# Loads of the next set in a deformable gather: from ScalarE's DMA queue to SyncE's, in another order and at another pace

## The chip, the cores and the metric

One core of a Trainium2 chip runs the kernel. The metric is the time on the device in microseconds. TensorE does the matrix products, VectorE, ScalarE and GpSimd the elementwise work, and SyncE here only issues transfers. ScalarE and GpSimd can issue transfers too. Sixteen DMA engines carry them all; each issuing engine has a queue of its own to them.

## The reference, cut to what matters

Four layers follow each other, each `x = x + layer(groupnorm(x))`: a selective scan, a mixture of experts, a bottleneck of three deformable resamplings with convolutions between, and a fixed linear map. The change touches the resampling alone, which runs three times, on 256, 64 and 64 channels of 8 images of 32 x 32 pixels:

```
off = conv3x3(x, ow) + ob                    # two offsets for each channel and pixel
py = clip(row + off_y, 0, H - 1);  px = clip(column + off_x, 0, W - 1)
out = v00*(1-wy)*(1-wx) + v01*(1-wy)*wx + v10*wy*(1-wx) + v11*wy*wx
```

where `v00` to `v11` are the four pixels of the same channel around `(py, px)`. So each output pixel is a weighted sum with a hat function of the row and one of the column.

## The kernel before, in words

`build_gather` is the resampling. It is called three times, tagged `g1`, `g2` and `g3` ("the three stages" below), for 16, 4 and 4 *sets* of 128 channels. The stages before it leave in device memory the pixels (`dense`), the coordinates of every channel (`coords`, columns and rows, each as two parts whose sum is exact) and the row coordinates once more (`whole`).

A set has two halves of 512 output pixels and 8 groups in each: 16 *quads*, so called since four blocks of four channels are done at once. 24 sets make 384 quads. Quad `q` is done in *turn* `q`, and every engine walks through the turns in an order written out by hand:

- SyncE sends the row coordinates of three of four channels to all partitions that need them, four transfers of 192 KB a quad (`send_rows`, L2004), into one of `SB = 8` buffers. It waits until VectorE has read that buffer's last quad, so it is 8 quads ahead. Once every 8 quads it stores a result (L2011).
- TensorE spreads coordinates to partitions with a matmul by a matrix of ones and zeros (`spread_step`, L2110): four for the columns of the next quad, one for the fourth channel's rows two quads ahead. It multiplies the pixels with the row weights (`rows_step`, L2125) and folds the products (`fold_step`, L2135).
- ScalarE takes the spread coordinates out of PSUM (L2050) and gives the hat's slope.
- VectorE does the same for the three sent channels (`relu`, L2076, "the clamp of the sent rows", for the quad two turns ahead) and multiplies row sums by column weights (`weigh`, L2087).
- GpSimd clamps the row weights (L2068).

Each set also needs twelve loads of its own, with two buffers: four *image loads* of 128 KB (L1970) into `img`, four *column loads* of 256 KB (L1976) and four *row parts* of 64 KB (L1981) into `coord`. A column load goes to 16 partitions and a row part to 16, an image load to 32. TensorE waits for all eight coordinate loads at a set's first spreading step (L2109), which for the row coordinate of quad 0 is two turns before the set begins, and for all four image loads at its first `rows_step`. `load_part` numbers them. For the first set SyncE issues them: columns, row parts, images, just behind the rows of quad 0. For every later set ScalarE issues two at the end of each of turns 1 to 6 of the set before, in the same order; the column loads wait for `rows_summed`, so that the buffers that they and the loads behind them overwrite are free.

Of the kernel before, what the change touches and what calls it, by code (L numbers as in the profile page):

```python
# [5 lines left out]
F32 = mybir.dt.float32  # L6
# [10 lines left out]
SIDE = 32  # L17
# [10 lines left out]
CM = 64  # L28
# [4 lines left out]
CROWS = 80  # L33
# [1904 lines left out]
def build_gather(nc, ps, consts, dense, coords, whole, gathered, sets, tag):  # L1938

    with ExitStack() as ctx:  # L1940
        st = Stage(nc, ctx, tag)
        sem = st.sem
        spread, fold, index = (consts[name] for name in ("spread", "fold", "index"))
        KB, VB, PB, SB = 3, 2, 2, 8
# [23 lines left out]
        def load_image(queue, wait, s, r):  # L1968
            mine = slice(r * SIDE, (r + 1) * SIDE)
            queue.dma_start(img[mine, s % 2].rearrange("p t q j -> p (t q j)"),  # L1970
                         dense[s, :, mine, :].rearrange("i q j -> i (q j)")).then_inc(sem(f"img_loaded{s % 2}"), 16)

        def load_columns(queue, wait, s, r):
            if s >= 2:
                wait.wait_ge(sem("rows_summed"), PER_SET * (s - 1))
            queue.dma_start(coord[16 * r:16 * (r + 1), s % 2].bitcast(F32),  # L1976
                         coords[s, 1, r * SIDE:(r + 1) * SIDE].rearrange("(t q) s n -> (q s) t n", t=4))\
              .then_inc(sem(f"coord_loaded{s % 2}"), 16)

        def load_rows(queue, wait, s, t):  # L1980
            queue.dma_start(coord[CM:CROWS, s % 2, t].bitcast(F32),  # L1981
                         coords[s, 0].rearrange("(r t q) s n -> t r q s n", r=4, t=4)[t, :, 0:2]
                         .rearrange("r q s n -> r (q s) n")).then_inc(sem(f"coord_loaded{s % 2}"), 16)

        def load_part(queue, wait, s, i):
            if i < 4:
                load_columns(queue, wait, s, i)
            elif i < 8:
                load_rows(queue, wait, s, i - 4)
            else:  # L1990
                load_image(queue, wait, s, i - 8)

        with nc.Block() as block:

            @block.sync
            def _(sp):
# [10 lines left out]

                def store(r):
# [4 lines left out]

                send_rows(0)
                for i in range(12):
                    load_part(nc.sync, sp, 0, i)
                for q in range(1, SB):
                    send_rows(q)
                for q in range(SB, Q):
                    send_rows(q)  # L2020
                    r, i = divmod(q - SB - 2, QUADS)
                    if i == 0 and r:
                        store(r - 1)
# [6 lines left out]
            def _(act):  # L2030
# [6 lines left out]
                for n in range(-2, Q):  # L2037
# [15 lines left out]
                    s, i = divmod(n - 1, PER_SET)  # L2053
                    if 0 <= i < 6 and 0 <= s < sets - 1:
# [591 lines left out]
```

## Time and profile before

| | |
|---|---|
| median of three runs | 4685.84 us (4676.03 to 4692.97) |
| the profiled execution's own time | 4685.84 us |
| its span, from first to last instruction | 4683.9 us |
| TensorE busy | 3856.3 us, 82% |
| VectorE busy | 3287.2 us, 70% |
| ScalarE busy | 1860.6 us, 40% |
| moved by the DMA engines | 624.12 MB |
| first send of rows in the first stage | 2559.3 us |
| last clamp of sent rows in the third stage | 4488.0 us |

The three stages lie in the second half of the span. A trace names each instruction by its line, and gives for an engine's idle time what ended it. "Time to landing" of a transfer is from its issue to the moment its semaphore tells of its arrival; where transfers share a semaphore, its steps are counted off in order of issue.

### The profile page before, as it was taken

To read this page: it belongs to the slowest core of one execution; us is meant where nothing else is said; L and a number is where in the kernel's file an instruction comes from. 1 tells how busy PE (TensorE), PEld (TensorE's weight loads), DVE (VectorE), ACT (ScalarE), POOL (GpSimd) and SP (SyncE) were. 2 spreads that over 40 slices of the span, in tenths; PEclk is the share of its full clock that TensorE was granted. 3 is DMA by queue.
4 is the path that set the end of the run, shared out by engine and by line. 5 is a ranking of instruction groups with operands and counts; after the bars stand their busy time and mean duration, and the time that the engine had idled before them with its cause. 6 is when DMAs were issued, how large, how long until landed. Compare 5 with 4: busy or idle time off the path is not lost. (4 is left out here: it accounts for less than half of the span.)

```text
span 4683.9 us, 75502 instructions
## 1 busy us (share of the span) xinstructions
PE 3856.3 (82%) x26950; PEld 1947.8 (42%) x26998; DVE 3287.2 (70%) x4277; ACT 1860.6 (40%) x3203; POOL 1704.8 (36%) x2099
## 2 busy tenths in 40 slices
PE   2888877888659997499995999999998669858976
PEld 2433433334158775377774233223332423332322
DVE  7687887787767676666663688778877558636854
ACT  1322222222025443100000688778877257516730
POOL 0122222222244235211210566656655346425620
PEclk6898989898659998699997899999999879987987
DMA  0000000000065456323334999999996599579922
GB/s 29 10 27 28 18 18 28 18 27 19 18 207 172 157 178 207 100 96 113 102 101 109 230 244 245 227 236 223 241 232 167 158 216 242 103 122 230 243 93 99
DMA packets 343951, 624.12 MB, mean 133 GB/s; under 512 B 177996, under 2 KB 230028, under 8 KB 337444
## 3 DMA queue, kind: packets, MB, share of 16 engines
q1 hardware_dynamic: 318868, 547.22, 44.3%
q10 hardware_dynamic: 12432, 38.55, 4.5%
q0 software_dynamic: 12288, 33.57, 2.2%
q8 instruction: 221, 3.62, 0.3%
q14 instruction: 142, 1.16, 0.1%
HBM read 463.71 MB, written 155.45 MB: 132 GB/s over the span
## 5 line engine op out<-in xcount | busy, mean ns | idle before, releaser
L2068 POOL TENSOR_SCALAR g_kw<-g_kw 128x512 f32<-128x512 f32 x1536 | 956.9, 647 | 708.1 <-ACT g_kw L2050 631.0
L2050 ACT ACTIVATE g_vw<-ps,l_index 128x512 f32<-128x512 f32 x1536 | 968.6, 684 | 303.6 <-PE ps L2110 303.3
L2087 DVE SCALAR_TENSOR_TENSOR g_prod<-g_vw,ps 128x1024 f32<-128x1024 f32 x768 | 903.1, 1217 | 246.0 <-PE ps L2125 245.7
L2110 PE MATMUL ps<-g_coord,l_spread 80*128 80x512 f32 x1920 | 683.6, 455 | 123.6 <-DMA g_coord<-coords 123.2
L2110 PEld LDWEIGHTS ps<-g_coord,l_spread 80*128 80x128 f32 x1920 | 315.9, 196 | 823.8 <-ACT g_vw L2050 639.8
L1926 PE MATMUL ps<-o_planes,o_w 128*128 128x512 f32 x2304 | 571.9, 410 | 30.0 <-DVE o_planes L1826 16.3
L2125 PE MATMUL ps<-g_kw,g_img 32*32 32x512 f32 x12288 | 470.2, 630 | 77.6 <-DVE g_prod L2087 41.2
L1926 PEld LDWEIGHTS ps<-o_planes,o_w 128*128 128x128 f32 x2304 | 442.0, 193 | 153.8 <-issue 16.3
L2076 DVE TENSOR_SCALAR g_kw<-g_rows,l_index 128x1536 f32<-128x1536 f32 x384 | 390.9, 1018 | 150.3 <-DMA g_rows<-whole 150.2
L2135 PE MATMUL ps<-g_prod,l_fold 128*32 128x512 f32 x3072 | 425.0, 624 | 5.7 <-DVE g_prod L2087 4.7
L750 PE MATMUL ps<-l_rows_p,l_sel 72*128 72x512 bf16 x768 | 275.1, 446 | 177.5 <-DVE l_seen L617 87.1
L426 POOL TENSOR_TENSOR l_acc<-l_acc,l_seen 128x1024 f32<-128x1024 f32 x112 | 263.2, 2350 | 423.3 <-DVE l_seen L617 423.3
L2050 ACT ACTIVATE g_kw<-ps,l_index 128x512 f32<-128x512 f32 x384 | 264.1, 688 | 265.5 <-PE ps L2110 248.2
L608 DVE TENSOR_TENSOR_SCAN l_states<-ps,l_dbx 128x1024 f32<-128x1024 f32 x128 | 293.2, 2291 | 23.9 <-PE ps L750 20.0
L1531 PE MATMUL ps<-l_w,l_xt 128*128 x894 | 242.2, 406 | 10.6 <-DVE l_xt L1356 8.7
L750 PEld LDWEIGHTS ps<-l_rows_p,l_sel 72*128 72x128 bf16 x768 | 70.1, 106 | 386.4 <-DVE l_seen L617 138.4
L666 PE MATMUL ps<-l_xn,l_in_w 128*128 128x512 f32 x384 | 217.0, 660 | 4.4 <-PEq L57 3.8
L1775 ACT ACTIVATE o_planes<-o_fresh 128x512 fp32r<-128x512 f32 x64 | 36.9, 625 | 456.5 <-DVE o_fresh L1819 456.2
L780 PE MATMUL ps<-l_backward,l_ssm_xt 128*128 128x512 bf16 x751 | 183.7, 407 | 30.0 <-DVE l_ssm_xt L630 29.0
L2125 PEld LDWEIGHTS ps<-g_kw,g_img 32*32 32x32 f32 x12288 | 107.7, 105 | 237.1 <-issue 187.3
L128 POOL TENSOR_TENSOR l_moments<-l_moments,l_minus_half 128x2 f32<-128x2 f32 x24 | 22.7, 944 | 493.0 <-DVE l_moments L97 402.1
L604 DVE TENSOR_TENSOR l_dbx<-ps,l_xp 128x1024 f32<-128x1024 f32 x128 | 155.6, 1215 | 54.6 <-PE ps L750 54.6
(312 smaller groups left out, 4943.4 us busy)
## 6 DMA issues: line engine op xcount, KB each, us to landing
g_rows<-whole SPq DMA_DIRECT2D x1536, 192.0 KB, 11.9
coords<-o_parts SPq DMA_DIRECT2D x32, 1024.0 KB, 3.9
l_x<-xcur SPq DMA_DIRECT2D x24, 1024.0 KB, 7.0
g_coord<-coords ACTq DMA_DIRECT2D x84, 256.0 KB
l_token<-taken SPq DMA_DIRECT2D x149, 128.0 KB
given<-l_y SPq DMA_DIRECT2D x149, 128.0 KB
coords<-o_parts SPq DMA_DIRECT2D x32, 512.0 KB, 5.6
gathered<-g_res SPq DMA_DIRECT2D x48, 256.0 KB, 20.9
```

What stands on the lines that cost most here:

```text
L426: ins = nc.gpsimd.tensor_tensor(acc[:, h, :], acc[:, h, :], seen[:, i % 2, :], ALU.add)
L608: nc.vector.tensor_tensor_scan(states[:, i % 2, :], ps[:, 0:2 * HALF], dbx[:, i % 2, :], 0.0, ALU.mult, ALU.add).then_inc(sem("da_used"), 1)
L750: ins = nc.tensor.matmul(ps[:, lo:lo + HALF], sel[:, q, :], rows_p[:, mine, h, j * HALF:(j + 1) * HALF], start=True, stop=True)
L1531: ins = nc.tensor.matmul(up(n), xt[:, n % 2, c, k, :], w13[:, a, k, bass.ds(expert[n], 1), :].rearrange("p e f -> p (e f)"), start=(k == 0 ...
L1926: ins = nc.tensor.matmul(bank(i, a), w[:, wi, k, c, a, z, :], planes[:, slot(m, a), xi, k, :, z:z + SIDE], start=(n == 0), stop=(n == len( ...
L2050: nc.scalar.activation(to, bank(a % RING), ACT.Relu, bias=index[:, 0:1]).then_inc(sem("ring_read"), 1)
L2068: nc.gpsimd.tensor_scalar(part, part, 1.0, 0.0, ALU.min, ALU.max).then_inc(sem("clamped"), 1)
L2076: nc.vector.tensor_scalar(kw[:, q % KB, 1:4, :].rearrange("p c n -> p (c n)"), rows[:, q % SB].rearrange("p c n -> p (c n)"), index[:, 0:1 ...
L2087: nc.vector.scalar_tensor_tensor(prod[:, n % PB, 2 * half:2 * half + 2, :].rearrange("p r n -> p (r n)"), vw[:, n % VB, 2 * half:2 * half ...
L2110: nc.tensor.matmul(bank(a % RING), spread[:, h, c if kind == "v" else 4, :], coord[:, s % 2, t, j * HALF:(j + 1) * HALF], start=True, stop ...
L2125: ins = nc.tensor.matmul(ps[c * SIDE:(c + 1) * SIDE, lo:lo + HALF], img[mine, s % 2, g // 2, channel_of(g % 2, c), :], kw[mine, n % KB, c, ...
L2135: ins = nc.tensor.matmul(ps[r * SIDE:(r + 1) * SIDE, FOLD_BANK * HALF:(FOLD_BANK + 1) * HALF], fold[:, g, :], prod[:, n % PB, r, :], start ...
```

## The change

The twelve loads of the next set are issued by SyncE instead of ScalarE. `send_rows(q)` is followed by one of them: with `s, i = divmod(q - SB - 1, PER_SET)` part `i` of set `s + 1` goes out for `i` from 0 to 11, that is behind the rows of quads 9 to 15 of set `s` and quads 0 to 4 of set `s + 1`. `load_part` numbers images first (0 to 3), then columns (4 to 7), then row parts (8 to 11). The wait on `rows_summed` stands ahead of the image loads. For the first set of a stage the order of issue stays as it was. ScalarE's loop issues nothing.

```diff
-        def load_image(queue, wait, s, r):
...
-        def load_columns(queue, wait, s, r):
-            if s >= 2:
-                wait.wait_ge(sem("rows_summed"), PER_SET * (s - 1))
...
-        def load_part(queue, wait, s, i):
-            if i < 4:
-                load_columns(queue, wait, s, i)
-            elif i < 8:
-                load_rows(queue, wait, s, i - 4)
-            else:
-                load_image(queue, wait, s, i - 8)
...
+                def load_image(s, r):
+                    if s >= 2:
+                        sp.wait_ge(sem("rows_summed"), PER_SET * (s - 1))
...
+                def load_part(s, i):
+                    if i < 4:
+                        load_image(s, i)
+                    elif i < 8:
+                        load_columns(s, i - 4)
+                    else:
+                        load_rows(s, i - 8)
+
                 send_rows(0)
-                for i in range(12):
-                    load_part(nc.sync, sp, 0, i)
+                for i in range(4, 12):
+                    load_part(0, i)
+                for i in range(4):
+                    load_part(0, i)
                 for q in range(1, SB):
                     send_rows(q)
                 for q in range(SB, Q):
                     send_rows(q)
+                    s, i = divmod(q - SB - 1, PER_SET)
+                    if i < 12 and s + 1 < sets:
+                        load_part(s + 1, i)
...
-                    s, i = divmod(n - 1, PER_SET)
-                    if 0 <= i < 6 and 0 <= s < sets - 1:
-                        for part in (2 * i, 2 * i + 1):
-                            load_part(nc.scalar, act, s + 1, part)
```

## Rows read from the trace of the kernel before

**Rows 1.** The page: busy times, costliest groups, DMA.
```profile
PE 3856.3 (82%) x26950; PEld 1947.8 (42%) x26998; DVE 3287.2 (70%) x4277; ACT 1860.6 (40%) x3203; POOL 1704.8 (36%) x2099
...
L2110 PE MATMUL ps<-g_coord,l_spread 80*128 80x512 f32 x1920 | 683.6, 455 | 123.6 <-DMA g_coord<-coords 123.2
...
q10 hardware_dynamic: 12432, 38.55, 4.5%
```

**Rows 2.** Line L2076, one row for each stage: first and last start.
```profile
L2076 DVE TENSOR_SCALAR g_kw<-g_rows,l_index x255: 1011/1014/1436, 2583.3 to 3611.3; 128x1536 f32<-128x1536 f32 x128
...
L2076 DVE TENSOR_SCALAR g_kw<-g_rows,l_index x63: 1012/1014/1022, 3781.9 to 4036.0; 128x1536 f32<-128x1536 f32 x63
...
L2076 DVE TENSOR_SCALAR g_kw<-g_rows,l_index x63: 1012/1014/1059, 4231.6 to 4488.0; 128x1536 f32<-128x1536 f32 x63
```

**Rows 3.** Timeline: start, us, engine, line, idle before; turns with loads of ACT.
```profile
2865.12 0.64 ACTq L1981 DMA_DIRECT2D g_coord<-coords  x1
2865.84 2.35 DVE L2087 SCALAR_TENSOR_TENSOR g_prod<-g_vw,ps 128x1024 f32<-128x1024 f32 x2 [0.53 <-PE ps L2125]
...
2873.47 2.35 DVE L2087 SCALAR_TENSOR_TENSOR g_prod<-g_vw,ps 128x1024 f32<-128x1024 f32 x2 [0.53 <-PE ps L2125]
```

**Rows 4.** Waits of VectorE after each stage's start: total us, times, longest.
```profile
DVE g_kw L2076 <- DMA g_rows<-whole: 37.5, 17, 4.3
...
DVE g_kw L2076 <- DMA g_rows<-whole: 14.5, 8, 2.8
...
DVE g_kw L2076 <- DMA g_rows<-whole: 4.0, 1, 4.0
```

**Rows 5.** Timeline of VectorE where it waits for rows.
```profile
2950.27 1.02 DVE L2076 TENSOR_SCALAR g_kw<-g_rows,l_index 128x1536 f32<-128x1536 f32 x1 [4.31 <-DMA g_rows<-whole]
...
2967.86 1.01 DVE L2076 TENSOR_SCALAR g_kw<-g_rows,l_index 128x1536 f32<-128x1536 f32 x1
```

**Rows 6.** Line L2004, one quad each: issue time, time to landing.
```profile
L2004 SPq DMA_DIRECT2D g_rows<-whole x4: 311/428/471, 2681.2 to 2682.5; - x4
...
DMA to landing us min/median/max: 12.7/14.4/19.2
...
L2004 SPq DMA_DIRECT2D g_rows<-whole x4: 311/422/423, 2715.8 to 2717.0; - x4
...
DMA to landing us min/median/max: 3.9/5.0/8.0
...
L2004 SPq DMA_DIRECT2D g_rows<-whole x4: 311/423/712, 2888.5 to 2889.8; - x4
...
DMA to landing us min/median/max: 8.9/10.2/20.1
...
L2004 SPq DMA_DIRECT2D g_rows<-whole x4: 310/421/427, 2900.0 to 2901.3; - x4
...
DMA to landing us min/median/max: 6.0/7.4/19.5
```

**Rows 7.** Timeline of VectorE: when those quads are used.
```profile
2902.76 1.01 DVE L2076 TENSOR_SCALAR g_kw<-g_rows,l_index 128x1536 f32<-128x1536 f32 x1
...
2929.47 1.01 DVE L2076 TENSOR_SCALAR g_kw<-g_rows,l_index 128x1536 f32<-128x1536 f32 x1
```

**Rows 8.** Line L2004 at the first stage's start, quad 6.
```profile
L2004 SPq DMA_DIRECT2D g_rows<-whole x4: 421/421/422, 2577.5 to 2578.9; - x4
...
DMA to landing us min/median/max: 15.6/16.2/21.2
```

**Rows 9.** Stretches: span, busy us of each engine, PE clock, DMA share, GB/s.
```profile
2564.00:2572.00 8.00, 0.00 (x0) 0.00 (x0) 1.02 (x1) 0.00 (x0) 0.00 (x0) 0.50 1.04 127
2584.00:2592.00 8.00, 8.00 (x64) 2.72 (x48) 6.33 (x7) 4.84 (x8) 4.15 (x7) 0.50 1.03 250
```

**Rows 10.** Line L2076, the first turns of the first and third stage.
```profile
L2076 DVE TENSOR_SCALAR g_kw<-g_rows,l_index x5: 1014/1014/1020, 2583.3 to 2601.9; 128x1536 f32<-128x1536 f32 x5
...
L2076 DVE TENSOR_SCALAR g_kw<-g_rows,l_index x8: 1014/1014/1021, 4231.6 to 4270.0; 128x1536 f32<-128x1536 f32 x8
```

More of the change, by code:

```diff
@@ L1966, in build_gather @@
                 ring.append(task)
-        def load_image(queue, wait, s, r):
-            mine = slice(r * SIDE, (r + 1) * SIDE)
-            queue.dma_start(img[mine, s % 2].rearrange("p t q j -> p (t q j)"),
-                         dense[s, :, mine, :].rearrange("i q j -> i (q j)")).then_inc(sem(f"img_loaded{s % 2}"), 16)
-        def load_columns(queue, wait, s, r):
-            if s >= 2:
-                wait.wait_ge(sem("rows_summed"), PER_SET * (s - 1))
[L1976 to L1983, printed above, removed]
-        def load_part(queue, wait, s, i):
-            if i < 4:
-                load_columns(queue, wait, s, i)
-            elif i < 8:
-                load_rows(queue, wait, s, i - 4)
-            else:
-                load_image(queue, wait, s, i - 8)
         with nc.Block() as block:
@@ L2006, in send_rows, with load_columns, load_rows @@
                           .then_inc(sem(f"rows_sent{q % SB}"), 16)
+                def load_image(s, r):
+                    if s >= 2:
+                        sp.wait_ge(sem("rows_summed"), PER_SET * (s - 1))
+                    mine = slice(r * SIDE, (r + 1) * SIDE)
+                    sp.dma_start(img[mine, s % 2].rearrange("p t q j -> p (t q j)"),
+                                 dense[s, :, mine, :].rearrange("i q j -> i (q j)")).then_inc(sem(f"img_loaded{s % 2}"), 16)
+                def load_columns(s, r):
+                    sp.dma_start(coord[16 * r:16 * (r + 1), s % 2].bitcast(F32),
+                                 coords[s, 1, r * SIDE:(r + 1) * SIDE].rearrange("(t q) s n -> (q s) t n", t=4))\
+                      .then_inc(sem(f"coord_loaded{s % 2}"), 16)
+                def load_rows(s, t):
+                    sp.dma_start(coord[CM:CROWS, s % 2, t].bitcast(F32),
+                                 coords[s, 0].rearrange("(r t q) s n -> t r q s n", r=4, t=4)[t, :, 0:2]
+                                 .rearrange("r q s n -> r (q s) n")).then_inc(sem(f"coord_loaded{s % 2}"), 16)
                 def store(r):
```

## The prediction

> **What bounds the kernel now.** I read the page first, for the share of each engine and for the costliest groups; then one line of the gather (the clamp of the sent rows on VectorE, L2076, once a quad) from stage to stage, as a clock of its turns; then the waits of VectorE, the timeline of single turns, and line L2004 quad by quad, for the time that a row transfer takes to land.
>
> The page shows the gather's groups at the top, and the largest DMA wait of TensorE, 123.6 us on the coordinates; the waits of that kind are the three stage starts, when nothing has been loaded yet [rows 1]. From the timeline the reader sees the period of an undisturbed turn: two turns take 2873.47 - 2865.84 = 7.63 us, so 3.815 us each, VectorE waits 0.53 us for TensorE in each, and this is so in turns in which ScalarE has issued loads [rows 3]. So TensorE sets the turn and the issues on ScalarE are hidden.
>
> Against that period stand the three stages, from the clamp of their quad 1 to that of their last quad: 1028.0, 254.1 and 256.4 us for 254, 62 and 62 turns, where 3.815 would give 969.0, 236.5 and 236.5 [rows 2]. The excess is 59.0 + 17.6 + 19.9 = 96.5 us, and only this excess can be moved. Three parts of it:
> - VectorE waits for rows after the stage starts, 37.5 + 14.5 + 4.0 = 56.0 us in 26 waits [rows 4]. They come in about seven groups, one in a set that is hit. After one group TensorE runs slow for a few turns: 17.59 us for four turns instead of 15.26, so 2.3 us each [rows 5], 16 us for seven.
> - The first turns of a stage are slow too: TensorE's granted clock there is 0.50, its level of 1.2 GHz, after it had stood idle until the coordinates came [rows 9]. 18.6 us for four turns is 3.3 over in the first stage, 38.4 for seven is 11.7 over in the third [rows 10]; the second is taken like the first, 18 in all.
> - What is left, 6 us, is single longer turns.
>
> Why do rows come late? A quad is sent 29.5 us before it is used (sent 2900.0, used 2929.47) [rows 6, 7]. The four transfers of a quad count one semaphore, so the largest time to landing is that of the last DMA engines to finish. It is 19.2 us just after a burst of loads and 8.0 us nine turns later, but 19.5 us at the same place three sets on, while the smallest is then only 6.0 [rows 6]. So some DMA engines fall behind the rest, by (19.5 - 8.0) / 3 = 3.8 us a set, until a burst carries them past 29.5. 
>
> The issues: ScalarE's were hidden, so their removal is worth 0; if that cover were absent, a set would lose 12 x 0.4 to 0.6, some 6 us. SyncE sends four transfers of 0.42 us a turn; with a part of 0.43 to 0.64 it is busy 2.3 of 3.8 us, again 0. Behind its new wait stand the rows of later quads, and VectorE behind them; but the wait asks for products that VectorE has used before the clamp that lets SyncE get there, so 0. The first parts of each stage keep their order, so 0.
>
> What changes is the queue. First, a part no longer slips past rows in a queue of its own, and no longer holds back rows that were sent before it. The burst of 1.8 MB in six turns becomes at most 0.26 MB a turn. With nothing added between older rows, the last landing stays under 29.5 us, and I take all 56 + 16 = 72 us as saved.
>
> Second, the last row part is issued late. It goes out behind the rows of quad 4 of its own set, and TensorE needs it 0.5 us before the clamp of quad 0. That leaves 29.5 - 4 x 3.815 - 1.3 - 0.6 - 0.5 = 11.9 us. In the kernel before it left at 2865.12 for a use at 2902.76, with 37 us to spare [rows 3, 7]. The transfers at this place of the set needed 20.1 us in that same set [rows 6]. So a new wait, of TensorE on the coordinates, stands where the wait for rows is taken away.
>
> At a stage's start it is certain that the queue is full. Quad 6 lands at 2577.5 + 21.2 = 2598.7 [rows 8]. Before the last row part 14 quads of 0.786 MB stand in line, at 250 GB/s 3.15 us each, 44 us; images 2 us; columns 1.05 MB at 127 GB/s, the rate when nothing but coordinates moves, 8 us, or 4 at 250 [rows 9]; row parts on four engines, each at a sixteenth of 250 GB/s, 4 us. That is 54 to 58 us, so it lands at 2653 to 2657. It is needed 11 turns after 2601.9 less 0.5, at 2643.4 [rows 10]: a wait of 10 to 14. If the quads go as fast as a backlog was seen to fall, 11.2 us in nine turns, they take 2.6 us each [rows 6] and the wait is 2 to 6. The queue is full here, as in the 250 GB/s row, so I take 11, and 11 for the second stage. In the third the same quad is used 8 us later (68.9 us after quad 1 instead of 60.6) [rows 10], which leaves 3. Together 25 us, from 4 to 34. TensorE idles in it and its clock may fall as at the start: 3.3 + 3.3 + 2.3 = 9, from 0 to 18.
>
> At the other 18 set boundaries the wait equals what the slow engines gained since the one before, for each wait sets them back. If they gain 3.8 us a set as before, it is 18 x 3.8 = 69 us. If the columns no longer run at 127 GB/s on them, because the other engines are done with theirs, they gain 4 us less, and it is 0. Most of a set's columns should fall out of step so, and I take 1.5 us each, 27 us.
>
> The Trainium skill (DMA: Bandwidth & Descriptors, "Why a DMA increments its semaphore by 16 and not by 1") says that a transfer uses as many engines as divide both outermost dimensions, and a row part has 4 outermost on its source. The count of 148 packets agrees with 4.
>
> **Sum.** -72 + 25 + 9 + 27 = -11 us. The profiled execution took 4685.84 us, with 1.9 us around its span, and is also the median of the three runs; so 4675 us. The ends: -72 + 4 = -68 gives 4618, and -72 + 34 + 18 + 69 = +49 gives 4735.
>
> **Rivals.**
> - *Smooth queue.* Spread out, the parts keep the slow engines from gaining at all, and no boundary but a stage's first waits, 10 us in all with 6 for the clock: -72 + 16 = -56, 4630 us. For it speaks that the smallest times to landing go back to 4 us within a set [rows 6]; against it, that the same bytes stay on the same engines.
> - *The wait moves, and grows.* The slow engines keep gaining 3.8 us a set. The old order let them run 29.5 us late before anyone noticed; the new one allows 11.9 on the last row part, and every boundary pays: +49, 4735 us. It turns to a loss from about 2.1 us a boundary on (72 - 25 - 9 = 38 over 18). For it speaks the 20.1 us against 11.9; against it, that this 20.1 holds the rest of a burst that is gone.
> - *Nothing moves.* The waits for rows come from the bytes on the slow engines and the queue makes no odds: the 72 us stay and no new wait comes, 4686 us. The Trainium skill (DMA: Bandwidth & Descriptors, "Issuing engines are not separate DMA queues") says that transfers interleave on the same 16 engines whoever issues them, which saves only issue time; by that alone nothing would move. The trace shows that the order has a part too: quads sent before a burst land late.
>
> **How the numbers follow.** My forecast 0.42, its own range 4660 to 4692; smooth 0.22, grown wait 0.24, nothing 0.12. A change under 0.3%, 14 us, can't be told from none. The forecast lies near that edge: some 0.15 of its 0.42 are faster, 0.25 within, 0.02 slower. So faster 0.37, same 0.36, slower 0.27. The range 4640 to 4728 leaves out half of the smooth case and a third of the grown one.
>
> **What would show it.** L2076 after the change: waits for rows near 0 after the stage starts. L2110: new waits for the coordinates, about 11 us at the end of each stage's first set and 0 to 4 us at later ends, with slow turns behind them. Turns between stay at 3.815 us. The times to landing at quads 8 to 12 of a set stay under 25 us. I am wrong if rows still come late in the middle of a set, if the boundary waits pass 3 us each, or if ScalarE's turn gets shorter and pulls the period below 3.8.

## The result and the profile after

The change made the kernel slower: 4811.18 us (4802.17 to 4824.21, four runs) against 4685.19 us (4676.03 to 4692.97, four runs), a ratio of 1.0299 [1.0254, 1.0344]. The ratio goes over more executions than the medians beside it, here 13 of the changed kernel with a median of 4824.21 us; so it is in the experiments too. The forecast was 4675 us and its range ended at 4728. The profiled execution spans 4806.4 us, 122.5 more than the one before.

The changed file has one line more, so L2076 is now L2077, L2087 L2088 and L2110 L2111; rows are sent in L1979, row parts in L1996, and ScalarE's work on PSUM is L2055. First the page of the kernel after, the same lines as in [rows 1], with the clamp of the sent rows beside them. The last line is a kind of transfer, with KB and the median us from issue to landing.

```profile
PE 3919.6 (82%) x26950; PEld 1955.7 (41%) x26998; DVE 3285.4 (68%) x4277; ACT 1861.7 (39%) x3203; POOL 1703.7 (35%) x2099
...
L2111 PE MATMUL ps<-g_coord,l_spread 80*128 80x512 f32 x1920 | 708.8, 470 | 218.8 <-DMA g_coord<-coords 217.8
...
L2077 DVE TENSOR_SCALAR g_kw<-g_rows,l_index 128x1536 f32<-128x1536 f32 x384 | 389.5, 1014 | 93.9 <-DMA g_rows<-whole 93.8
...
q1 hardware_dynamic: 331300, 585.76, 48.4%
...
g_rows<-whole SPq DMA_DIRECT2D x1536, 192.0 KB, 9.1
```

Two waits have changed places. TensorE's on the coordinates rose from 123.6 to 218.8 us; VectorE's on the sent rows fell from 150.3 to 93.9 (both pages). TensorE is busy 63 us longer with the same 26,950 matmuls, which says that it ran slower.

Next the waits of the kernel after: total us, times, longest. The first two rows are the whole program, the third is the first stage behind its start.

```profile
PE ps L2111 <- DMA g_coord<-coords: 217.8, 22, 54.4
...
DVE g_kw L2077 <- DMA g_rows<-whole: 93.8, 6, 18.2
...
PE ps L2111 <- DMA g_coord<-coords: 56.3, 13, 17.6
```

VectorE's six waits for rows are the first two quads of each stage. The 56.0 us of [rows 4] are gone. TensorE's waits went from 3 to 22; all that is new comes at set boundaries.

Now L2077, one row for each stage, to be held against [rows 2]:

```profile
L2077 DVE TENSOR_SCALAR g_kw<-g_rows,l_index x255: 1012/1014/1021, 2584.8 to 3682.5; 128x1536 f32<-128x1536 f32 x128
...
L2077 DVE TENSOR_SCALAR g_kw<-g_rows,l_index x63: 1014/1014/1021, 3852.1 to 4132.9; 128x1536 f32<-128x1536 f32 x63
...
L2077 DVE TENSOR_SCALAR g_kw<-g_rows,l_index x63: 1014/1014/1021, 4327.5 to 4613.1; 128x1536 f32<-128x1536 f32 x63
```

An undisturbed turn still takes 3.816 us. 254, 62 and 62 of them are 969.3, 236.6 and 236.6 us; the stages took 1097.7, 280.8 and 285.6. The excess is 128.4 + 44.2 + 49.0 = 221.6 us, against 96.0 before, worked out in the same way. So 125.6 us of excess were added, and that is the whole slowdown. I sorted the starts of L2077, turn by turn, into three places (turns rounded to 0.01 us, so the sums are off by 1):

| excess over 3.816 us a turn, us | before | after |
|---|---|---|
| slow first turns of the stages | 18 | 8 |
| at the 21 set boundaries: TensorE's wait itself | 0 | 95 |
| at the 21 set boundaries: slow turns with it and behind it | 0 | 92 |
| elsewhere: VectorE's waits for rows | 56 | 0 |
| elsewhere: longer turns, some of them slow | 23 | 27 |
| sum | 97 | 222 |

(The 95 us are 17 waits: 55.8 in eleven, 19.9 in three and 19.4 in three. Two under 0.3 us are left out, and so are waits of that size in the sums below.) Half of what the new wait cost is not the wait. The boundary into set 4 shows how it looks. From the timeline of the kernel after, TensorE's first spreading of the new set with its wait, then VectorE's clamps, one a turn:

```profile
2858.14 1.19 PE L2111 MATMUL ps<-g_coord,l_spread 80*128 80x512 f32 x2 [5.76 <-DMA g_coord<-coords]
...
2852.92 1.01 DVE L2077 TENSOR_SCALAR g_kw<-g_rows,l_index 128x1536 f32<-128x1536 f32 x1
2863.72 1.01 DVE L2077 TENSOR_SCALAR g_kw<-g_rows,l_index 128x1536 f32<-128x1536 f32 x1
2870.26 1.01 DVE L2077 TENSOR_SCALAR g_kw<-g_rows,l_index 128x1536 f32<-128x1536 f32 x1
...
2889.87 1.01 DVE L2077 TENSOR_SCALAR g_kw<-g_rows,l_index 128x1536 f32<-128x1536 f32 x1
2895.78 1.01 DVE L2077 TENSOR_SCALAR g_kw<-g_rows,l_index 128x1536 f32<-128x1536 f32 x1
2899.60 1.01 DVE L2077 TENSOR_SCALAR g_kw<-g_rows,l_index 128x1536 f32<-128x1536 f32 x1
```

The wait is 5.76 us. The turn that holds it takes 10.80 us, then come four of 6.54 and one of 5.91, then 3.82 again. Together they are 20.0 us over. The stretches of the same boundary (columns as in [rows 9]; the last line is the kernel before) name the reason:

```profile
2830.00:2854.00 24.00, 21.81 (x269) 7.11 (x268) 20.63 (x20) 18.97 (x31) 15.05 (x24) 1.00 1.03 234
2858.00:2864.00 6.00, 5.86 (x45) 1.81 (x45) 2.54 (x3) 3.11 (x5) 2.34 (x4) 0.50 0.63 194
2866.00:2890.00 24.00, 24.00 (x178) 6.55 (x160) 12.25 (x12) 12.37 (x21) 9.36 (x16) 0.50 0.58 161
...
2866.00:2890.00 24.00, 23.05 (x277) 7.65 (x279) 20.50 (x19) 19.67 (x32) 15.85 (x26) 1.00 1.02 234
```

The granted clock is 1.00 (2.4 GHz) before the wait and 0.50 (1.2 GHz) behind it. TensorE is then busy 24.00 of 24 us and does 178 matmuls where it did 269. The kernel before has 1.00 in the same 24 us, with 277 matmuls.

How late was the load? TensorE wanted it at 2858.14 - 5.76 = 2852.4. The last row part had left at 2840.35. So the allowance was 12.0 us, as forecast (11.9), and TensorE went on 17.8 us after the issue. The semaphore of the coordinates shows who was last: its final 16 steps come in four groups of four, some 4 us apart, and end at 2858.00, as four row parts would bring them one behind the other, each with a step from each of four DMA engines. Three transfers of the quad sent just ahead of it show what stood in the queue (line L1979, columns as in [rows 6], then the row part's issue on SyncE):

```profile
L1979 SPq DMA_DIRECT2D g_rows<-whole x3: 421/422/427, 2839.0 to 2839.9; - x3
...
DMA to landing us min/median/max: 10.9/12.8/16.8
...
2840.35 0.63 SPq L1996 DMA_DIRECT2D g_coord<-coords  x1
```

### The profile page after: what moved, and what is told of

It is laid out like the page before. It is cut to its first block and busy times, and to the rows that moved or that the text cites. A ratio compares the mean times of both kernels' runs of the same rounds, so it can differ in the third digit from the quotient of the medians.

```text
span 4806.4 us, 75502 instructions
## 1 busy us (share of the span) xinstructions
PE 3919.6 (82%) x26950; PEld 1955.7 (41%) x26998; DVE 3285.4 (68%) x4277; ACT 1861.7 (39%) x3203; POOL 1703.7 (35%) x2099
## 3 DMA queue, kind: packets, MB, share of 16 engines
q0 software_dynamic: 12288, 33.57, 2.2%
## 5 line engine op out<-in xcount | busy, mean ns | idle before, releaser
L2088 DVE SCALAR_TENSOR_TENSOR g_prod<-g_vw,ps 128x1024 f32<-128x1024 f32 x768 | 903.3, 1218 | 428.9 <-PE ps L2126 428.9
L2055 ACT ACTIVATE g_vw<-ps,l_index 128x512 f32<-128x512 f32 x1536 | 968.5, 684 | 299.1 <-PE ps L2111 299.0
L2111 PE MATMUL ps<-g_coord,l_spread 80*128 80x512 f32 x1920 | 708.8, 470 | 218.8 <-DMA g_coord<-coords 217.8
L2111 PEld LDWEIGHTS ps<-g_coord,l_spread 80*128 80x128 f32 x1920 | 327.4, 203 | 949.8 <-ACT g_vw L2055 673.3
L2126 PE MATMUL ps<-g_kw,g_img 32*32 32x512 f32 x12288 | 491.5, 653 | 44.2 <-issue 7.4
L2077 DVE TENSOR_SCALAR g_kw<-g_rows,l_index 128x1536 f32<-128x1536 f32 x384 | 389.5, 1014 | 93.9 <-DMA g_rows<-whole 93.8
L2136 PE MATMUL ps<-g_prod,l_fold 128*32 128x512 f32 x3072 | 442.1, 646 | 6.3 <-DVE g_prod L2088 4.7
L2055 ACT ACTIVATE g_kw<-ps,l_index 128x512 f32<-128x512 f32 x384 | 264.0, 688 | 394.2 <-PE ps L2111 378.4
```

Source lines behind the costliest of these rows:

```text
L2055: nc.scalar.activation(to, bank(a % RING), ACT.Relu, bias=index[:, 0:1]).then_inc(sem("ring_read"), 1)
L2077: nc.vector.tensor_scalar(kw[:, q % KB, 1:4, :].rearrange("p c n -> p (c n)"), rows[:, q % SB].rearrange("p c n -> p (c n)"), index[:, 0:1 ...
L2088: nc.vector.scalar_tensor_tensor(prod[:, n % PB, 2 * half:2 * half + 2, :].rearrange("p r n -> p (r n)"), vw[:, n % VB, 2 * half:2 * half ...
L2111: nc.tensor.matmul(bank(a % RING), spread[:, h, c if kind == "v" else 4, :], coord[:, s % 2, t, j * HALF:(j + 1) * HALF], start=True, stop ...
L2126: ins = nc.tensor.matmul(ps[c * SIDE:(c + 1) * SIDE, lo:lo + HALF], img[mine, s % 2, g // 2, channel_of(g % 2, c), :], kw[mine, n % KB, c, ...
L2136: ins = nc.tensor.matmul(ps[r * SIDE:(r + 1) * SIDE, FOLD_BANK * HALF:(FOLD_BANK + 1) * HALF], fold[:, g, :], prod[:, n % PB, r, :], start ...
```

## The experiments

Each is timed against the kernel before, on the same chip, where that had medians of 4691 to 4696 us. "Excess" is the sum above. It and the waits come from one traced execution; where its time is 10 us or more off the median, the text says so.

**1. After, with the coordinates first and the images last, all on SyncE**

```diff
                     if i < 4:
-                        load_image(s, i)
+                        load_columns(s, i)
                     elif i < 8:
-                        load_columns(s, i - 4)
+                        load_rows(s, i - 4)
                     else:
-                        load_rows(s, i - 8)
+                        load_image(s, i - 8)
...
```

The wait on `rows_summed` goes back to the columns, and a stage's first set is loaded in the same order.

> The changed kernel with one thing put back: SyncE sends the columns first, then the row parts, then the images, still one load behind each quad. Theory (late last row part): the last row part now goes out four quads earlier, with 27 us to land instead of 12, so TensorE's waits for coordinates inside the stages (95 us in 17 waits in the changed kernel) fall under 10 us and the slow turns behind them go; 4610 to 4660 us. Rival (one queue): the loads lose because they share SyncE's queue with the rows, in whatever order; 4780 to 4820 us.

4758.18 us, ratio 1.0169 [1.0091, 1.0247], excess 173: between the two ranges. No wait for coordinates is left behind the stage starts. The images wait instead (whole program, waits of TensorE):

```profile
PE ps L2124 <- DMA g_img<-dense: 45.7, 13, 8.8
```

So at this pace the order only chooses which load is late: the one that is last in SyncE's queue.

**2. The same, two loads with each quad instead of one**

```diff
-                    if i < 12 and s + 1 < sets:
-                        load_part(s + 1, i)
+                    if i < 6 and s + 1 < sets:
+                        load_part(s + 1, 2 * i)
+                        load_part(s + 1, 2 * i + 1)
```

> As e1_sync_coords_first, but two loads behind each of six quads, the pace of the kernel before, on SyncE's queue. Theory: coordinates are in time, and rows sent before the burst are not held back by it, so both kinds of wait stay under 15 us in all; 4610 to 4680 us. Rival one (one queue): 4780 to 4820 us. Rival two (the burst itself makes rows late, on any queue): rows wait as in the kernel before, 50 us and more with slow turns, 4670 to 4700 us.

4706.64 us, 1.0028 [0.9997, 1.006], excess 136. TensorE waits for no load behind the stage starts, and VectorE waits for rows again: 66.1 us, 56.0 before. With the burst back, the lateness is back where it was. The waits are those of rival two, the time is 7 us above its range. (The traced execution took 4716.90 us.) This run also shows that SyncE's queue alone doesn't take the late rows away, though here too no load passes an older row.

**3. Before, one load a turn over twelve turns, on ScalarE**

```diff
-                    if 0 <= i < 6 and 0 <= s < sets - 1:
-                        for part in (2 * i, 2 * i + 1):
-                            load_part(nc.scalar, act, s + 1, part)
+                    if 0 <= i < 12 and 0 <= s < sets - 1:
+                        load_part(nc.scalar, act, s + 1, i)
```

> The kernel before with the pace alone changed: ScalarE issues one load at the end of each of twelve turns instead of two in six, same order. Theory: half the burst, so fewer rows are late (56 us of waits in the kernel before), coordinates still have 20 us and more; 4630 to 4670 us. Rival (bytes alone): the slow DMA engines carry the same bytes and rows are as late as before; 4680 to 4695 us.

4694.81 us, 1.0007 [0.9974, 1.004], as the rival said. Waits for rows 89.0 us: more, not fewer. Spreading the burst out doesn't help the rows by itself.

**4. Before, with the order and the pace of after, but on ScalarE's queue**

```diff
             if i < 4:
-                load_columns(queue, wait, s, i)
+                load_image(queue, wait, s, i)
             elif i < 8:
-                load_rows(queue, wait, s, i - 4)
+                load_columns(queue, wait, s, i - 4)
             else:
-                load_image(queue, wait, s, i - 8)
+                load_rows(queue, wait, s, i - 8)
...
+                    s, i = divmod(n, PER_SET)
+                    if 0 <= i < 12 and 0 <= s < sets - 1:
+                        load_part(nc.scalar, act, s + 1, i)
...
```

The wait on `rows_summed` moves to the images, as in after; a stage's first set keeps the order of before.

> The order and the pace of the changed kernel, but on ScalarE's queue: images, columns, row parts, one at the end of each of turns 0 to 11, so that the last row part again has about 12 us. Theory with the queue (the part is late because it stands behind rows): in a queue of its own it lands in under 10 us, waits for coordinates under 1 us a boundary; 4630 to 4700 us. Rival (the allowance alone): it is late in this queue too, about 3 us a boundary with slow turns; 4760 to 4820 us.

4688.28 us, 0.9995 [0.9962, 1.0028], inside the theory's range. This is the run that isolates the queue: against after it keeps the order and the pace. From the issue of the last row part to TensorE's need of it (the clamp of quad 0 less 0.5 us) there are 12.1 us in the median of the 21 sets in this kernel, and 12.1 in after. Here TensorE never waits for it. The timeline around the boundary into set 3, last row part on ScalarE and the clamps of VectorE:

```profile
2764.05 0.66 ACTq L1981 DMA_DIRECT2D g_coord<-coords  x1
...
2768.67 1.46 DVE L2075 TENSOR_SCALAR g_kw<-g_rows,l_index 128x1536 f32<-128x1536 f32 x1 [0.89 <-DMA g_rows<-whole]
2772.58 1.16 DVE L2075 TENSOR_SCALAR g_kw<-g_rows,l_index 128x1536 f32<-128x1536 f32 x1 [0.20 <-DMA g_rows<-whole]
2776.11 1.01 DVE L2075 TENSOR_SCALAR g_kw<-g_rows,l_index 128x1536 f32<-128x1536 f32 x1
```

Rows sent some 29 us earlier are late here, yet a row part issued at 2764.05 is there for a need at 2775.6: the semaphore's last step comes at 2772.7, 8.7 us after the issue, where it took 17.7 in the boundary of after shown above. So a load in a queue of its own doesn't stand behind the rows that SyncE has sent. The Trainium skill (DMA: Bandwidth & Descriptors, "Issuing engines are not separate DMA queues") says that transfers from different issuing engines interleave on the same 16 DMA engines. This run agrees: the row part lands between rows sent long before it. The page adds that issuing from several engines saves only issue time; here, with the same order, pace and room, the choice of queue was worth 4811 against 4688 us. Here the measurement decides.

**5. Before, with row parts read from evenly spaced rows.** The loads bring column coordinates in place of the fourth channel's row coordinates, the same 64 KB; the source now has 16 rows outermost instead of 4 x 4.

```diff
-                         coords[s, 0].rearrange("(r t q) s n -> t r q s n", r=4, t=4)[t, :, 0:2]
-                         .rearrange("r q s n -> r (q s) n")).then_inc(sem(f"coord_loaded{s % 2}"), 16)
+                         coords[s, 1, 0:SIDE].rearrange("(t q) s n -> t (q s) n", t=4)[t]).then_inc(sem(f"coord_loaded{s % 2}"), 16)
```

> The kernel before, but a row part reads 16 evenly spaced rows of the column coordinates (outermost dimension 16 on both sides) instead of 4 x 4 rows of the row coordinates: same bytes, same destination, same queue and time of issue, wrong data for the fourth channel's rows, so the output differs. Theory (a row part runs on 4 DMA engines, which fall behind the others): with 16 engines nothing falls behind, the largest time to landing stays within some 6 us of the smallest, ScalarE's queue has 12 more packets a set, waits for rows after the first sets are gone and the excess of the three stages falls from 96 to 30 to 55 us; 4630 to 4660 us where before is 4690. Rival (some engines are slow in themselves, or by instruction fetches): the gap grows as before, within 15 us of the kernel before.

4626.75 us, 0.9874 [0.9838, 0.9911], 3 us below the theory's range. Waits for rows 4.7 us behind the stage starts, excess 58. The page's packets of ScalarE's queue, and the rows' time to landing in the first stage (2600 to 3600 us):

```profile
q10 hardware_dynamic: 13440, 38.55, 4.4%
...
L2003 SPq DMA_DIRECT2D g_rows<-whole x972: 310/421/1958, 2600.0 to 3548.9; - x195
...
DMA to landing us min/median/max: 2.7/11.1/23.8
```

13,440 / 84 = 160 packets for a column load, an image and a row part, 12 more than the 148 of [rows 1], with the same 38.55 MB. 12 more completions mean 16 DMA engines where there were 4. The trace's semaphore steps say the same without the counts: a row part brings 5 in before (one right after the issue, then 4) and 16 here. The Trainium skill (DMA: Bandwidth & Descriptors, "Why a DMA increments its semaphore by 16 and not by 1") says that a transfer issued by SyncE or ScalarE uses the largest number up to 16 that divides both outermost dimensions, on the lowest-numbered DMA engines; the counts agree with 4 and 16. Besides, the stage starts got shorter: TensorE's wait on the coordinates is 113.9 us in all, where it was 123.6. The slowest landing fell from 34.9 us (the same stretch of before) to 23.8, below the 29.5 that a quad has. Which engines fall behind can be seen in before, in the 64 completions of one quad, four transfers on 16 engines. For the quad sent at 2888.5 us [rows 6] 48 of them come within 11.8 us, and the other 16 between 15.9 and 21.4. Over the quads of 2642 to 3600 us the gap ahead of the 49th completion is 2.9 us in the mean, and no other is above 0.9; in this run none is above 0.4. So in before four engines fall behind the other twelve, and with evenly loaded row parts none do. The issue of one got cheaper too (0.38 for 0.64 us), but ScalarE's issues were hidden before.

**6. After, with the same edit** (the fourth channel again gets column coordinates for its rows)

> The changed kernel with the same edit as e5_before_even_row_parts: evenly spaced rows of the column coordinates in place of the row coordinates, same bytes, so the output differs. Theory: without engines that fall behind, the last row part lands in under 12 us once the first set is over, waits for coordinates stay at the three stage starts (45 us of 95) and the slow turns behind the later ones go; 4690 to 4740 us. Rival (the position behind the rows alone makes it late): 95 us of waits stay, 4790 to 4820 us.

4710.88 us, 1.0053 [1.0022, 1.0083], inside the theory's range. That is 100 us less than after, 115 by the ratios. The traced execution took 4737.84 us, 27 above the median. TensorE's waits on the coordinates behind the stage starts fell from 95.1 to 50.6 us, of which 25.4 in the first stage (2600 to 3600 us):

```profile
PE ps L2110 <- DMA g_coord<-coords: 25.4, 7, 13.4
```

The uneven load explains about half of the waits. The other half comes with SyncE's queue itself: 37.5 of the 50.6 us are the three first boundaries of the stages (13.4, 21.6 and 2.5 us). This kernel is 84 us slower than experiment 5, which differs from it in queue, order and pace.

**7. After, with TensorE kept busy ahead of the wait.** Twelve more matmuls (onto a bank that is overwritten; they overlap and take 3.1 us together) stand before the first spreading of each set.

```diff
                     if j == 0 and g == 0:
+                        if s and kind == "k":
+                            for _ in range(12):
+                                nc.tensor.matmul(bank(a % RING), spread[:, h, 4, :], coord[:, (s - 1) % 2, 3, HALF:N],
+                                                 start=True, stop=True)
                         pe.wait_ge(sem(f"coord_loaded{s % 2}"), 128 * (s // 2 + 1))
```

> The changed kernel, with twelve more matmuls ahead of TensorE's first wait for the coordinates of every set but a stage's first: they multiply the old set's coordinates into the PSUM bank that the next matmul overwrites, some 5 us of work each time, result unused. Theory (of the 125 us lost about half is TensorE's clock, which falls while it waits): the filler covers waits up to 5 us, the clock stays at 2.4 GHz behind them, and the slow turns after the short waits go: 4710 to 4780 us although work is added. Rival (the slow turns have another cause, and the waits alone count): the filler adds its time where there is no wait, 4820 to 4880 us.

4829.57 us, 1.0293 [1.0241, 1.0345]. The traced execution took 4849.38 us. The stretches: filler and the turns behind it into set 4, filler and the turns behind it into set 5, where a wait of 2.3 us was left.

```profile
2889.00:2895.00 6.00, 6.00 (x57) 2.96 (x55) 2.84 (x3) 3.10 (x5) 2.34 (x4) 1.00 0.66 192
2896.00:2908.00 12.00, 11.66 (x166) 3.74 (x136) 10.02 (x10) 10.12 (x17) 8.12 (x13) 1.00 0.85 229
2953.00:2962.00 9.00, 6.74 (x50) 2.97 (x52) 1.96 (x3) 2.08 (x4) 2.34 (x4) 0.74 1.02 253
2964.00:2984.00 20.00, 20.00 (x136) 5.75 (x137) 9.85 (x9) 9.81 (x16) 7.02 (x12) 0.50 0.60 166
```

Where the filler covered the wait, the turn took 6.45 us and the clock stayed at 1.00. Where a wait was left, the clock fell, and five or six turns of 6.54 us followed in sets 3, 5 and 11 (in set 10, behind 3.05 us, one of 6.34). The time is in the rival's range, though its reason fails where the filler covered the wait. By the ratios the kernel is as slow as after (1.0293 and 1.0299): the filler adds 2.6 us a set, some 55 us in 21 sets, and saves about as much. So a boundary without idle time keeps the clock here, but filler is no cure.

**8. Before, with twelve row buffers instead of eight**

```diff
-        KB, VB, PB, SB = 3, 2, 2, 8
+        KB, VB, PB, SB = 3, 2, 2, 12
```

> The kernel before with twelve buffers of sent rows instead of eight, so that a quad is sent 45 us ahead instead of 29.5. Theory (rows are late when the slow DMA engines are more than 29.5 us behind; they gain some 4 us a set): no waits for rows in the second and third stage, and in the first only after about ten sets; excess 96 to 40 to 65 us; 4635 to 4665 us where before is 4690. Rival (rows are late for want of bandwidth in all, the buffers fill and drain alike): within 15 us of the kernel before.

4698.53 us, 1.0016 [0.9987, 1.0044], as the rival said; waits for rows 38.7 us behind the stage starts. Line L2004 from 2600 to 3600 us:

```profile
L2004 SPq DMA_DIRECT2D g_rows<-whole x966: 310/481/7187, 2599.9 to 3585.6; - x194
...
DMA to landing us min/median/max: 2.6/8.2/41.8
```

The lead that four more buffers should give, 45 us, is not kept: behind the first 20 quads of this stage it is 42.6 us in the median and 27.4 at the least. One issue on SyncE took 7.2 us (3.1 at most in before). That the longer issues come from more transfers outstanding isn't shown, since experiment 4 had one of 5.0 us with eight buffers. And DMA engines fall behind all the more: the gap ahead of a quad's 49th completion is 6.9 us in the mean.

**9. Before, with the row parts of later sets issued by GpSimd**, and counted in a semaphore of their own

```diff
...
-                            load_part(nc.scalar, act, s + 1, part)
+                            if not 4 <= part < 8:
+                                load_part(nc.scalar, act, s + 1, part)
...
+                    s, i = divmod(q - 1, PER_SET)
+                    if i < 4 and 0 <= s < sets - 1:
+                        load_rows(nc.gpsimd, pool, s + 1, i)
...
+                        if s:
+                            pe.wait_ge(sem(f"part_loaded{s % 2}"), 64 * ((s + 1) // 2))
```

> The kernel before, but the row parts of later sets are issued by GpSimd, one at the end of each of its turns 1 to 4, with a semaphore of their own; columns and images stay on ScalarE's queue, the output is the reference's. Theory (the row parts' bytes lie on four fixed DMA engines of the hardware queues): if GpSimd's queue spreads them over more engines, the largest time to landing stops growing from set to set, waits for rows in the middle of a stage go, as in e5_before_even_row_parts, and GpSimd, idle for 1.3 us a turn, hides its issues; 4625 to 4660 us where before is 4690. Rival one (GpSimd's queue uses the same four): within 15 us of before. Rival two (GpSimd's issues take more than its idle time and delay the clamps): 4700 us and more.

4629.18 us, 0.987 [0.9834, 0.9906], inside the theory's range, and with experiment 12 the fastest of all here that compute the whole result; excess 44, waits for rows 7.2 us. The page's queues of ScalarE and GpSimd:

```profile
q10 hardware_dynamic: 10752, 33.04, 3.8%
q0 software_dynamic: 19008, 39.10, 2.9%
```

A row part took (12432 - 10752) / 84 = 20 packets from ScalarE and takes (19008 - 12288) / 84 = 80 from GpSimd, which had 12,288 before. The Trainium skill (DMA: Bandwidth & Descriptors, "Why a DMA increments its semaphore by 16 and not by 1") says that all 16 DMA engines complete a transfer from GpSimd's queue, while its data lie on 16 of them or on a run of fewer that moves on from one transfer to the next. The trace agrees with the first: a row part from GpSimd brings 16 semaphore steps, 5 from the other queues. The slow landings are gone, at most 25.1 us in the first stage, and so is the gap ahead of the 49th completion. GpSimd pays 84 x 0.59 us, which are hidden: it is busy 38% of the span.

**10. After, with the row parts on ScalarE**

```diff
-                    if i < 12 and s + 1 < sets:
+                    if i < 8 and s + 1 < sets:
...
+                    s, i = divmod(n - 1, PER_SET)
+                    if 0 <= i < 4 and 0 <= s < sets - 1:
+                        nc.scalar.dma_start(coord[CM:CROWS, (s + 1) % 2, i].bitcast(F32),
...
```

> The changed kernel, but the row parts go out on ScalarE's queue, one at the end of each of turns 1 to 4; SyncE keeps images and columns, whose last is now due 27 us after its issue. Theory one (the slow engines gain some 4 us a set whatever the order, and waits for coordinates were what set them back): coordinates are in time, the lag grows and rows are late again, 40 to 70 us of waits in all; 4670 to 4710 us. Theory two (a smooth queue keeps them from gaining): neither wait, 4620 to 4650 us. Rival (one queue costs by itself): 4760 us and more.

4717.39 us, 1.0055 [1.0015, 1.0094], 7 us above the range of theory one. The traced execution took 4735.36 us. The row parts now have 39 us to spare, and still TensorE waits 27.9 us on coordinates and VectorE 19.5 on rows. So theory one has the coordinates wrong: the column loads left on SyncE are late too. Ahead of set 11 TensorE waits 4.1 us, and the semaphore's last step comes 27.0 us after the last column load's issue and 41.5 us after the last row part's.

**11. After, with the row parts on GpSimd**

```diff
-                    if i < 12 and s + 1 < sets:
+                    if i < 8 and s + 1 < sets:
...
+                    s, i = divmod(q - 1, PER_SET)
+                    if i < 4 and 0 <= s < sets - 1:
+                        nc.gpsimd.dma_start(coord[CM:CROWS, (s + 1) % 2, i].bitcast(F32),
...
```

> The changed kernel with the row parts issued by GpSimd at the end of its turns 1 to 4; SyncE keeps images, then columns, one behind each quad, the last column load due 27 us after its issue. Theory (all that the change lost came from the row parts on four slow engines, late in SyncE's queue): no waits for rows or coordinates but at the stage starts, as in e9_row_parts_gpsimd; 4615 to 4650 us. Rival (SyncE's queue holds up columns or rows by itself, as the 4717 us of e10_after_row_parts_scalar may mean): 4670 us and more.

4664.27 us, 0.9933 [0.9905, 0.996], excess 88 in a traced execution of 4674.73 us. That is better than before but outside both expectations, and 33 us behind experiment 12 on the same chip. Two things in the trace make up most of the difference, 44 us of excess against experiment 9.

The first is a wait for a load after all. At the end of the first stage's first set TensorE sits idle for 4.8 us, which the profile puts down to "issue", that is to nothing that it can name. But the last column load, issued at 2620.20, landed 31.6 us later, at 2651.8, just when TensorE went on:

```profile
L1991 SPq DMA_DIRECT2D g_coord<-coords x1: 717/717/717, 2620.2 to 2620.2; - x1
...
DMA to landing us min/median/max: 31.6/31.6/31.6
...
2651.87 1.19 PE L2118 MATMUL ps<-g_coord,l_spread 80*128 80x512 f32 x2 [4.77 <-issue]
```

With the slow turns behind it this boundary cost 12 us. The other such waits behind the stage starts are 2.4 us for rows.

The second is single turns of 8 to 9 us, with slow turns behind some of them: 9.2 us at quad 14 of set 1, 8.2 at quad 14 of set 8, 8.1 at the end of the second stage's first set. They cost 33 us together. In each TensorE stops in the middle of a group of matmuls between which the program has no wait. In the third case 14 of the 32 matmuls of `rows_step` run, then 3.27 us nothing, then the other 18:

```profile
3831.39 1.08 PE L2133 MATMUL ps<-g_kw,g_img 32*32 32x512 f32 x14
3835.75 1.10 PE L2133 MATMUL ps<-g_kw,g_img 32*32 32x512 f32 x18 [3.27 <-issue]
...
q8 instruction: 1, 0.02, 1.8%
```

The last line is a DMA queue in 3831.5 to 3836 us: one packet of 16 KB, of the kind "instruction". In the stages such a packet comes about every 11 us. This one ended at 3833.85, and TensorE went on 1.9 us later. All traces of this case have 42 pauses of TensorE of 0.9 us or more behind the stage starts that are put down to "issue". One is the wait for the column load above. The other 41 end 1.3 to 2.0 us after the end of such a packet. So in these turns TensorE was, as far as the traces tell, waiting for instructions that come through the same busy DMA engines. That its packets were late for the traffic wasn't tested, nor why experiment 9 has one such long turn (9.3 us; it and those behind it cost 9) and this run three.

**12. Experiment 9 with one load a turn instead of two**

```diff
-                    if 0 <= i < 6 and 0 <= s < sets - 1:
-                        for part in (2 * i, 2 * i + 1):
-                            if not 4 <= part < 8:
-                                load_part(nc.scalar, act, s + 1, part)
+                    if 0 <= i < 8 and 0 <= s < sets - 1:
+                        load_part(nc.scalar, act, s + 1, i if i < 4 else i + 4)
```

> e9_row_parts_gpsimd with the pace halved: ScalarE issues one column or image load at the end of each of turns 1 to 8 instead of two in four turns. Theory (without slow engines the queues drain within a set, so the burst is hidden): no difference beyond the noise from e9_row_parts_gpsimd, 4620 to 4640 us. Rival (the burst still costs, by late rows in the sets after a stage's start): 10 to 20 us less than e9_row_parts_gpsimd.

4630.97 us, 0.9865 [0.9828, 0.9902]: the same as experiment 9, as the theory said. The traced execution took 4642.13 us. With the row parts on GpSimd and the rest on ScalarE, the pace makes no odds.

## Why the prediction was wrong, step by step

**Held.** TensorE sets the turn, and removing ScalarE's issues changed nothing: 3.816 us before and after. The last row part has 11.9 us (12.0 in the set shown). VectorE's waits for rows vanish, 56 us, though not shown to be for the reason given. The prediction has it that parts in SyncE's own queue, at a slower pace, hold back no older rows; but queue without pace (experiment 2) left 66 us and pace without queue (3 and 4) 89 and 62. Of the kernels with row parts on four engines only after and experiments 1 and 7 have 11 us or less, and all three stop TensorE at the boundaries for a load, which gives the transfers of rows time to catch up. The new wait is TensorE's on the coordinates, at the end of each stage's first set and at later boundaries. Row parts run on 4 DMA engines, which fall behind (experiments 5 and 9). The rival "the wait moves, and grows" is what happened, and it had a chance of 0.24. Its price, 4735 us, was too low.

**"72 us as saved" was 56.** The 16 us for slow turns behind late rows were not saved on balance: outside the starts and boundaries, turns other than waits cost 23 us before and 27 after.

**The coordinate waits were mis-sized.** The sum had 25 + 27 = 52 us; they were 95. At the three first boundaries 17.6 + 13.1 + 13.8 = 44.5, where I had 11 + 11 + 3. In the first stage the last row part was needed at 2644.4, as forecast (2643.4), but landed at 2661.9, where the backlog had been added up to 2653 to 2657. At the other 18 they were 50.6, that is 2.8 us each and not 1.5. The step that failed there was "Most of a set's columns should fall out of step so": I let the row parts' lag be paid back by the columns, against the 3.8 us a set of [rows 6]. Nor was the third stage 8 us kinder. Its first set had three slow turns just ahead of the boundary, behind a pause of 2.2 us that ended 1.5 us after an instruction packet as in experiment 11, and it waited 13.8 us anyway.

**The clock was the step that failed most.** "3.3 + 3.3 + 2.3 = 9" charged the fall of TensorE's clock at three boundaries alone, and the other eighteen were priced as the bare wait. It cost 92 us at all the boundaries together. Every boundary whose wait was 1.8 us or more (13 of them) had a slower turn with it or behind it; the four with waits of 0.4 to 1.3 had none. How many slow turns follow doesn't come from the length of the wait: 5.0 us were followed by six turns of 6.5 us in one set and by one in another, 17.6 by one of 6.1. The trace of before had the warning in it. I had myself charged 2.3 us for each group of waits for rows, and used no such charge at the eighteen boundaries where TensorE itself waits.

By these steps: -56 (rows) + 95 (waits) + 92 (slow turns at boundaries) + 4 (turns elsewhere) - 10 (slow starts, 18 to 8) = +125 us, which is the measured difference.

**Why the waits are there at all.** Two things act together, and the experiments take them away one at a time. The row parts load 4 of 16 DMA engines, which run behind; in before, the backlog had 29.5 us of buffers to hide in, and the parts in ScalarE's queue went past it. After puts the last part behind that backlog with 12 us to go. Even loading (6 against after) takes 100 us away; the other queue (4 against after) takes all of the loss. The two overlap, since 100 and 123 us are more than the 126 lost. The rival "nothing moves" holds for pace and order on ScalarE's queue (experiments 3 and 4) but not for the queue. The "smooth queue" fails: in after, TensorE waited at 14 boundaries besides the three first, and on ScalarE the loads spread over twelve turns left 62 to 89 us of waits for rows. And the 72 us that I wanted to save had another cure: experiment 9 gains 62 us (4691.26 to 4629.18) with the issue of 84 transfers moved to GpSimd.

**Open.** How many slow turns follow a wait wasn't explained. The pauses that end behind an instruction packet stand in all fourteen traces, in after too (five, 8.5 us of idle time); what makes them long or short was not tried. The trace doesn't number the DMA engines, so that the row parts use the same four each time is inferred from the 16 late completions of 64.

## What to carry to other kernels

A load with little time to spare doesn't belong in the queue that holds the deepest prefetch, for it waits there for everything ahead of it; in a queue of its own it had the same 12 us and was never late. Before moving or pacing loads, count the packets of each kind: a small transfer whose source has 4 rows outermost can hold back large ones on the engines that it shares. Price a wait of TensorE with the slow turns behind it: here they cost as much again. And where idle time is put down to nothing, look at when loads landed and when instruction packets came before calling it unexplained.

## What the runs showed of the hardware

- Behind a wait of TensorE the granted clock stood at 0.50 and turns took 6.54 us instead of 3.82, for up to six turns (set 6), though TensorE was then busy all the time (24.00 of 24 us in the stretch shown). Waits as short as 1.8 us had slower turns behind them.
- A row part took 20 packets in a hardware queue and 80 in GpSimd's, for the same 64 KB; its issue took 0.64 us on ScalarE and 0.59 on GpSimd.
- In before the last 16 of a quad's 64 completions came late, with a mean gap of 2.9 us ahead of them; with 16 rows outermost, or with the row parts on GpSimd's queue, no gap stands there (under 0.2 us).
- 41 pauses of TensorE of 0.9 us and more that have no releaser ended 1.3 to 2.0 us after a 16 KB packet of the instruction queue had ended.
- One issue on SyncE took up to 7.2 us with twelve buffers, 5.0 (experiment 4) and 3.1 (before) with eight, against medians of 0.48 and 0.42.
